# State products of two heads alternated, TensorE's front re-ordered, and 48 left-over rows of the shared expert as one gate-and-up operand

## The diff under test

It has three parts.

- The state products (`y_of`): the three products of a unit are issued for head 0 and head 1 in turn. Before, all three of head 0 were followed by all three of head 1.
- The order of TensorE's front. The first convolution of unit 2 is put ahead of the scores of unit 1, its second ahead of the first squares. The product of the two output projections goes to banks 0 and 5, its operands lie in both halves of the partitions, and ScalarE copies it earlier. The third convolution of unit 3 comes before the first turned expert input; half-step 4 comes between the output of unit 2 and the squares of unit 3; the second turned expert input follows half-step 9 and no longer half-step 8, on ScalarE and VectorE too.
- The left-over chunk (number 1, `REST`): its 48 gate rows are columns 0 to 47 and its 48 up rows columns 64 to 111 of one operand of 128 columns, and its 48 down rows lie in partitions 64 to 111. A half-step of this chunk has three products of 256 columns in place of six. ScalarE writes zeros into partitions 0 to 63 and puts the Silu of the gate into partitions 64 to 127. The transfer that brings chunks 0 and 1 becomes four transfers.

```diff
-        mo_sb = cut(4, P)
+        mo_sb = cut(2, P)
...
-        mo_ps = bank[1][:, L:L + D * C].rearrange("p (d c) -> p d c", d=D)
+        mo_ps = (bank[0][:, L:L + C], bank[5][:, 0:C])
...
+        def parts(v, i):
+
+            return v.rearrange("p (k c) -> p k c", k=3)[:, 0::2, :] if i == REST else v
+
+        def staged_in(i):
+
+            return 16 * (i // PC // NSTAGE) + 16 + (3 * 16 if i // PC % NSTAGE == 0 else 0)
...
+            rest = REST * CH
+            sp.dma_start(w_stage[:, 0, 0:rest + HALF], wall_d[:, 0:rest + HALF]).then_inc(w_in[0], 16)
+            sp.dma_start(w_stage[:, 0, rest + HALF:rest + P], wall_d[:, rest + P:rest + P + HALF]).then_inc(w_in[0], 16)
+            for half in range(2):
+                sp.dma_start(w_stage[P - HALF - HALF * half:P - HALF * half, 0, rest + 2 * P:rest + 3 * P],
+                             wall_d[HALF * half:HALF * half + HALF, rest + 2 * P:rest + 3 * P]).then_inc(w_in[0], 16)
+            for i in range(1, NP):
...
-                pool.tensor_tensor(w_lo[:, at], staged(i), w_hi[:, at].bitcast(F32), ALU.subtract).then_inc(wlo_ready, 1)
+                pool.tensor_tensor(parts(w_lo[:, at], i), parts(staged(i), i), parts(w_hi[:, at].bitcast(F32), i), ALU.subtract).then_inc(wlo_ready, 1)
...
-            act.dma_start(mo_sb[0:HALF, :, :], mo_d).then_inc(mo_in, 16)
+            for d in range(D):
+                act.dma_start(mo_sb[d * HALF:d * HALF + HALF, :, :], mo_d[:, 2 * d:2 * d + 2, :]).then_inc(mo_in, 16)
...
-                act.wait_ge(w_in[i // PC % NSTAGE], 16 * (i // PC // NSTAGE) + 16)
+                act.wait_ge(w_in[i // PC % NSTAGE], staged_in(i))
                 if i >= NW:
                     act.wait_ge(down_done, i + 1 - NW)
-                act.activation(w_hi[:, w_at(i)], staged(i), ACT.Copy).then_inc(whi_ready, 1)
+                act.activation(parts(w_hi[:, w_at(i)], i), parts(staged(i), i), ACT.Copy).then_inc(whi_ready, 1)
...
             silus_cz(0)
+            act.wait_ge(mo_ready, 1)
+            for d in range(D):
+                act.activation(mo_w[:, d, :], mo_ps[d], ACT.Copy, scale=cols[:, GN[d]:GN[d] + 1]).then_inc(mo_copied, 1)
             high_parts(1)
             silus_xb(1)
             high_parts(2)
...
-            act.wait_ge(mo_ready, 1)
-            act.wait_ge(dtall_ready, 1)
-            for d in range(D):
-                act.activation(mo_w[:, d, :], mo_ps[:, d, :], ACT.Copy, scale=cols[:, GN[d]:GN[d] + 1]).then_inc(mo_copied, 1)
...
-                act.activation(s_t[i % 2][:, 0:L], half_ps[i][:, 0:L], ACT.Silu).then_inc(half_s, 1)
+                gate = half_ps[i][:, 0:L]
+                if i % SPLIT == REST:
+
+                    act.activation(s_t[i % 2][0:HALF, 0:L], gate[0:HALF, :], ACT.Copy, scale=0.0)
+                    act.activation(s_t[i % 2][HALF:P, 0:L], gate[0:HALF, :], ACT.Silu).then_inc(half_s, 1)
+                else:
+                    act.activation(s_t[i % 2][:, 0:L], gate, ACT.Silu).then_inc(half_s, 1)
...
-                if i == 8:
+                if i == 9:
                     keep_x2(1)
                     experts_high(1)
-                if i == 9:
+                if i == 10:
                     score_sigmoid()
...
-                dve.tensor_tensor(a_t[i % SPLIT][:, s * L:s * L + L], half_ps[i][:, L:2 * L], s_t[i % 2][:, 0:L], ALU.mult).then_inc(half_a, 1)
+                up = half_ps[i][:, 0:L] if i % SPLIT == REST else half_ps[i][:, L:2 * L]
+                dve.tensor_tensor(a_t[i % SPLIT][:, s * L:s * L + L], up, s_t[i % 2][:, 0:L], ALU.mult).then_inc(half_a, 1)
...
             half_hidden(8)
+            half_hidden(9)
             experts_low(1)
-            half_hiddens(9, SPLIT)
+            half_hiddens(10, SPLIT)
...
-                if u == U - 1:
-                    pe.wait_ge(mo_copied, D)
...
+                src, one, both = (0, 0, P) if d == 0 else (1, P, 0)
+                first = slice(0, L) if d == 0 else slice(P, LB)
+                last = slice(L, LB) if d == 0 else slice(0, P)
+
+                def head(h):
+                    return y_ps[u][HD * h:HD * h + HD, :], lmask[u][:, h, :]
+
                 for h in range(NHD):
-                    o = y_ps[u][HD * h:HD * h + HD, :]
-                    m = lmask[u][:, h, :]
-                    src, one, both = (0, 0, P) if d == 0 else (1, P, 0)
-                    m0 = m[:, 0:L] if d == 0 else m[:, P:LB]
-                    m1 = m[:, L:LB] if d == 0 else m[:, 0:P]
-                    pe.matmul(o[:, one:one + P], xdt[u][:, src, h, :], m0[:, one:one + P], start=True, stop=True)
-                    pe.matmul(o[:, both:both + P], xdt[u][:, src, h, :], m0[:, both:both + P], start=True, stop=False)
-                    ins = pe.matmul(o[:, both:both + P], xdt[u][:, 1 - src, h, :], m1, start=False, stop=True)
+                    o, m = head(h)
+                    pe.matmul(o[:, one:one + P], xdt[u][:, src, h, :], m[:, first][:, one:one + P], start=True, stop=True)
+                for h in range(NHD):
+                    o, m = head(h)
+                    pe.matmul(o[:, both:both + P], xdt[u][:, src, h, :], m[:, first][:, both:both + P], start=True, stop=False)
+                for h in range(NHD):
+                    o, m = head(h)
+                    ins = pe.matmul(o[:, both:both + P], xdt[u][:, 1 - src, h, :], m[:, last], start=False, stop=True)
                 ins.then_inc(y_ready, 1)
...
-            pe.wait_ge(mo_in, 16)
+            pe.wait_ge(mo_in, D * 16)
             for d in range(D):
-                ins = pe.matmul(mo_ps[:, d, :], mo_sb[0:HALF, 2 * d, :], mo_sb[0:HALF, 2 * d + 1, :], start=True, stop=True)
+                part = here[d][0]
+                ins = pe.matmul(mo_ps[d], mo_sb[part, 0, :], mo_sb[part, 1, :], start=True, stop=True)
             ins.then_inc(mo_ready, 1)
...
             scores_of(0)
+            pe.wait_ge(mo_copied, D)
             proj_c(1)
             tokens_of(1)
+            conv(2, 0, xb_ps[2][:, 0:L])
             scores_of(1)
             y_of(0)
             y_of(1)
             spread(2)
             spread(3)
-            conv(2, 0, xb_ps[2][:, 0:L])
+            conv(2, 1, xb_ps[2][:, L:2 * L]).then_inc(xb_ready, 1)
             squares_of(0)
             out_of(0)
             squares_of(1)
             out_of(1)
-            conv(2, 1, xb_ps[2][:, L:2 * L]).then_inc(xb_ready, 1)
             gates(1)
             proj_c(2)
             proj_xb(3)
...
-                for kind in range(2):
+                for kind in range(1 if p == REST else 2):
...
             pe.wait_ge(msq_ready, D)
+            proj_c(3)
             experts_input(0)
-            proj_c(3)
             tokens_of(2)
...
             half_steps(2, 4)
             squares_of(2)
             out_of(2)
+            half_step(4)
             squares_of(3)
             out_of(3)
-            half_steps(4, 9)
+            half_steps(5, 10)
             experts_input(1)
-            half_step(9)
+            half_step(10)
             logits_of(1)
-            half_steps(10, SPLIT)
+            half_step(11)
```

More of the change, by code:

```diff
@@ L34 @@
 NC = SC + RC
+REST = SC - 1
 CH = 3 * P
@@ L301, in _ @@
             sp.dma_start(rows[:, ROW_OPB:ROW_END], rows_d[:, ROW_OPB:ROW_END].partition_broadcast(P).rearrange("p a c -> p (a c)")).then_inc(rows_in, 16)
-            for i in range(NP):
+            rest = REST * CH
[5 more added lines that the diff above has]
+            for i in range(1, NP):
                 if i >= NSTAGE:
```

## What the kernel has to compute

```python
def _mamba2(u, ...):                       # once per direction, on 64 of the 128 channels
    zxbcdt = u @ in_w.T
    xBC = silu(conv_b + sum(xp[:, k:k + l, :] * conv_w[:, k] for k in range(4)))
    dt = softplus(dt + dt_bias)
    # h = exp(dt * A) * h + dt*x B ;  y_t = h C
    y = (y + xh * D) * silu(z)
    return _rmsnorm(y, gnorm_w) @ outp_w.T
out = concat([out_f, out_b], -1) @ op_w.T + op_b          # x = x + (xn + out)
...
def _mlp(x, gw, uw, dw):
    return silu(x @ gw.T) * (x @ uw.T) @ dw.T
rw = _route(x, gate_w, gate_bias)          # sigmoid scores, 4 of 8 groups, top 8, normalised, x 2.5
routed = einsum('eth,te->th', vmap(_mlp)(Wg, Wu, Wd), rw)
out = routed + _mlp(x, Sg, Su, Sd)         # Sg, Su: [176, 128], Sd: [128, 176]
```

## The kernel as it stood

| | before |
|---|---|
| time, median of 3 (lowest to highest), us | 144.62 (144.51 to 144.63) |
| profiled execution: its own time / span of the slowest core, us | 144.6 / 142.9 |
| span of the 8 cores, us | 141.8 to 142.9 |
| TensorE matmul busy, us (share of the span) | 135.1 (95%) |
| VectorE busy | 118.4 (83%) |
| ScalarE busy | 96.7 (68%) |
| GpSimd busy | 96.3 (67%) |
| chain that ended last, by engine | PE 68%, DVE 14%, issue 6%, ACT 5%, POOL 4% |
| TensorE busy in 80 to 120 us | 40.0 |
| VectorE busy in 80 to 120 us | 40.0 |
| TensorE's waits after 60 us | 0.5 (0.3 for VectorE, 0.2 for GpSimd) |
| granted TensorE clock | 1.00 in every stretch |

### One profiled run, no edit

The page is one execution under the profiler, slowest core; times in us unless marked ns, Lnnn a source line. Parts: engine busy times, 40 slices in busy tenths (PEclk is TensorE's granted clock), DMA queues, the critical chain, the costliest instruction groups (busy, mean ns, idle before and its releaser), DMA issues.

```text
span 142.9 us, 2587 instructions; the slowest of 8 cores (141.8 to 142.9 us)
## 1 busy us (share of the span) xinstructions
PE 135.1 (95%) x719; PEld 111.3 (78%) x719; DVE 118.4 (83%) x275; ACT 96.7 (68%) x201; POOL 96.3 (67%) x139
## 2 busy tenths in 40 slices
PE   5989989999999899999999999999999999999991
PEld 4656868889889799868877888888888888888850
DVE  2582878778759539987999999999999999999962
ACT  0458785369367885577988887777877698766530
POOL 4479173844876980067669999879878978785340
PEclk9999999999999999999999999999999999999999
DMA  5788704300653350004403333343133000000002
GB/s 87 212 203 175 275 3 119 112 0 0 159 167 91 99 146 7 0 0 121 101 0 110 115 112 114 107 108 87 41 101 110 0 0 0 0 7 0 2 2 73
DMA packets 5393, 11.32 MB, mean 79 GB/s; under 512 B 834, under 2 KB 1858, under 8 KB 5378
## 3 DMA queue, kind: packets, MB, share of 16 engines
q1 hardware_dynamic: 4592, 10.36, 26.9%
q10 hardware_dynamic: 786, 0.79, 1.9%
HBM read 10.89 MB, written 0.26 MB: 78 GB/s over the span
## 4 chain that ended last, share of the span: by engine, by line
PE 68%; DVE 14%; issue 6%; ACT 5%; POOL 4%; POOLq 1%; DVEq 0%; ACTq 0%
PE bank L955 16%; PE bank L957 15%; PE bank L956 15%; PE bank L919 4%; PE bank L965 3%; PE bank L966 3%; DVE arena L737 3%; POOL arena L416 2%; DVE arena L904 2%; PE bank L1031 1%; DVE arena L842 1%; PE bank L1054 1%; POOL h_lo L426 1%; PE bank L997 1%; PE bank L1033 1%
## 5 line engine op out<-in xcount | busy, mean ns | idle before, releaser
L364 POOL TENSOR_TENSOR w_lo<-w_stage,w_hi 128x384 fp32r<-128x384 f32 x46 | 47.4, 1042 | 25.5 <-ACT w_hi L454 24.5
L955 PE MATMUL bank<-x_hi,w_hi 128*128 128x512 f32 (+1 forms) x116 | 41.1, 355 | 0.4 <-DVE arena L737 0.3
L956 PE MATMUL bank<-x_hi,w_lo 128*128 128x512 f32 (+1 forms) x116 | 40.0, 345 | 0.0
L957 PE MATMUL bank<-x_lo,w_hi 128*128 128x512 f32 (+1 forms) x116 | 40.0, 345 | 0.0
L587 ACT ACTIVATE h_hi<-arena 128x512 fp32r<-128x512 f32 x46 | 28.6, 632 | 14.2 <-DVE arena L904 11.5
L426 POOL TENSOR_TENSOR h_lo<-arena,h_hi 128x208 fp32r<-128x208 f32 x46 | 31.6, 699 | 7.3 <-ACT h_hi L587 7.0
L904 DVE TENSOR_TENSOR arena<-arena,bank 128x512 f32<-128x512 f32 x44 | 28.7, 674 | 0.0
L883 DVE TENSOR_TENSOR h_lo<-arena,h_hi 128x304 fp32r<-128x304 f32 x46 | 28.2, 637 | 0.3 <-ACT h_hi L587 0.3
L955 PEld LDWEIGHTS bank<-x_hi,w_hi 128*128 128x128 f32 x116 | 21.9, 189 | 4.1 <-issue 1.3
L842 DVE TENSOR_TENSOR arena<-bank,arena 128x512 f32<-128x512 f32 x34 | 23.0, 677 | 1.4 <-PE bank L957 1.4
L957 PEld LDWEIGHTS bank<-x_lo,w_hi 128*128 128x128 f32 x116 | 21.9, 189 | 2.7
(11 more groups left out here) (151 smaller groups left out, 171.2 us busy)
## 6 DMA issues: line engine op xcount, KB each, us to landing
w_stage<-in_wall SPq DMA_DIRECT2D x23, 384.0 KB, 3.5
arena<-in_wc SPq DMA_DIRECT2D x2, 256.0 KB, 5.7
arena<-in_wc SPq DMA_DIRECT2D x1, 384.0 KB, 7.9
arena<-in_wc ACTq DMA_DIRECT2D x1, 256.0 KB, 6.4
arena<-in_x SPq DMA_DIRECT2D x1, 128.0 KB, 2.4
arena<-in_x ACTq DMA_DIRECT2D x1, 128.0 KB, 3.2
arena<-in_wc ACTq DMA_DIRECT2D x1, 128.0 KB, 5.2
arena<-in_mo ACTq DMA_DIRECT2D x1, 128.0 KB, 9.2
```

The source lines that it names most:

```text
L364: pool.tensor_tensor(w_lo[:, at], staged(i), w_hi[:, at].bitcast(F32), ALU.subtract).then_inc(wlo_ready, 1)
L955: pe.matmul(o, wk[0], hi, start=first, stop=False)
L956: pe.matmul(o, wk[1], hi, start=False, stop=False)
L957: return pe.matmul(o, wk[0], lo, start=False, stop=final)
```

## On the chip

The kernel now needs 0.96% less time.

The changed kernel takes 143.22 us (median of 4, 143.07 to 143.4) against 144.62 us before: a ratio of 0.9904, 95% interval 0.9886 to 0.9921, or 1.4 us less (1.1 to 1.6).

The account below looks back on a forecast made before the run. The prediction took TensorE to bound the kernel, unless VectorE held it back. Its terms, 1.2 + 0.6 + 0.7 + 0.5 = 3.0 us, less a third, gave 2.0 us saved: 142.6 us, range 141.4 to 143.9.

Parts of the forecast that it names:

- the premise: Whole kernel: TensorE, busy 135.1 of 142.9 us, is the bound, so time taken out of its front should arrive at the end.
- the reservation: After 60 us: VectorE, which has hardly a wait there either, might hold back the time gained on TensorE.
- The state products: 0.4 us a unit: TensorE's front: alternating the heads saves 0.4 us per unit, 1.6 for four, about 0.4 lost to the second unit's mask: 1.2.
- The wait of 0.62 us ahead of the scores: TensorE's front, ahead of the second unit's scores: a convolution half that has to run anyway fills the wait, 0.6 us gained.
- holes further on, 0.5: TensorE's front: expert half-steps moved ahead of the last squares and the second turned input fill some 0.5 us of holes.
- The left-over chunk, 0.7: Half-steps of that chunk: three products fewer for each sequence, 0.36 us per three, 0.7 us saved in all.
- One more half-step ahead of the second turned input: Start of the router's chain: one more half-step in front of it on three engines, about 0.4 us against the gain.
- ScalarE's added activations and the four transfers: Left-over chunk: two more activations on ScalarE and first weights in four transfers, named as counting against the gain, without a size.
- the way to a slower kernel: Late split transfers make in-order ScalarE delay the second unit's activations, router's chain late too: 145.2 us; slower given 0.06.
- The third taken off for VectorE: Long stretch: VectorE waits for TensorE only 1.4 us, so a third comes off the summed gain, leaving 2.0 us.
- the sum of 3.0 us: TensorE's total gain: state products 1.2, filled wait 0.6, left-over chunk 0.7 and filled holes 0.5 us.

## Looking back

### Why the prediction was right in direction and range, and where it failed

The forecast was 142.6 us (141.4 to 143.9); the kernel takes 143.22, 1.4 us less than before. The direction and the range held, the gain was about two thirds of the forecast, and the premise under it was wrong.

**The main cause.** The state products of two heads, issued in turn, and a shorter first part of TensorE's program let the second sequence reach its router earlier: VectorE's norm ahead of it comes 34.8 us after TensorE's first time-step products in place of 36.4, on each of the eight cores. From that norm to TensorE's last group of products it takes 92.7 us before and after: a chain of norm, sigmoid with its table load, GpSimd's sums and VectorE's routing, and then VectorE's own stream, carry the gain to the end and add nothing. Alternation alone makes the kernel 0.82 us faster (143.88 us), the left-over chunk alone 0.32 (144.44 us). The rest, from the new order, was not run by itself: 0.25 us by the times, 0.44 at the norm by the traces.

**The premise: TensorE bounds the kernel, so time taken from its front arrives, unless VectorE holds it back.** It failed, and the reservation was the case. The forecast read it from 95% busy time and 0.5 us of waits after 60 us. With 0.72 us of TensorE work added behind the second router logits the changed kernel took 143.21 us, with 0.68 us added in the long stretch 142.98 us: both free. With one 512-column product added to VectorE in the same long stretch it took 143.70 us, and the last TensorE group came 0.49 us later (mean of eight cores) for the 0.60 us that such a product takes. Both engines show 40.0 us busy in the 40 us from 80 to 120; these counts do not tell which one sets the pace, the added work does. The Trainium skill, "Perfetto Trace Analysis", section "Identifying the Most-Contended Engine", says that matmul busy share does not show how near TensorE is to its limit, and that for VectorE the share is a fair measure. The runs agree: TensorE was counted as full and had 0.7 to 0.8 us of room, VectorE was counted as full and had about 0.1. That section has TensorE judged by the share of its weight loads instead, and would have the engine of the highest share optimised first. In the trace weight loads have 78% of the span and 33.1 of the 40 us, VectorE 84% and 40.0, so this points to VectorE, as the runs do.

**The state products: 0.4 us a unit, one unit's gain lost to its mask, 1.2 in all.** The loss was right: the second unit waited 0.24 us for VectorE's mask. The size was not: a unit gives 0.28 us (1.08 to 0.80), three give 0.84, and alone the alternation measured 0.82. The forecast took the overlap of the old order for an overlap at the seam of the two heads alone. The timeline of before has the starts of the second head's first product (21.85 and 22.01) ahead of the start of the first head's third (22.07), so a good part was overlapped already. Six products one after the other would take 1.3 us, an estimate from the 0.22 us of a single product of 128 columns; the old order took 1.08 to 1.12.

**The wait of 0.62 us ahead of the scores, 0.6 gained, and holes further on, 0.5.** This is where the largest part of the missing gain is: 1.1 us were forecast and 0.44 reached the norm. The wait was filled as foreseen, by a convolution half, and hid all 0.87 us of it: by the gates of the second sequence TensorE was that much further ahead. By the squares of the second sequence's first unit 0.63 us of it was left, by the norm 0.44 (all by difference, as the order was not run alone). One hole was tested: with half-step 4 moved back, the hole ahead of the squares was 0.44 us again and the kernel took 143.20 us, the same. A filled hole moves work forward; it helps only if the engine that then gets its input earlier is the one that sets the end. Behind the logits, time that TensorE had gained came back as waiting: its wait for VectorE there grew from 0.3 to 1.0 us.

**The left-over chunk, 0.7.** It gave 0.32 us alone. The products do cost 0.12 us each, but only the first sequence's three lie ahead of the router's chain; the second sequence's three lie behind it.

**One more half-step ahead of the second turned input, 0.4 lost.** Not on the chain. The logits did gain less (0.99 us where the norm gained 1.37 in the same two traces), but the sigmoid has to wait for ScalarE's table load, which started 1.38 us earlier, and so hid it. The Trainium skill, "ScalarE: Activation LUTs", section "What ACT_TABLE_LOAD costs", gives 1283 ns for the load; the trace agrees with 1.28 us. The same section adds about 1380 ns of draining for each switch; here the load begins at 47.05, where the activation before it ends (46.65 + 0.39), and the next activation starts at 48.35, so no such time is seen, and the measurement decides.

**ScalarE's added activations and the four transfers.** In the changed kernel they cost nothing that shows: ScalarE's first weight split, which needs the four transfers, started at 17.60 us with no wait listed before it, and the way to a slower kernel (145.2 us, a price without a working) did not occur. With the left-over chunk alone in the old order, the second activation held VectorE up, and the first routing reduction came 8.03 us after the norm in place of 7.87; in the changed kernel it comes after 7.86.

**The third taken off for VectorE.** The forecast did see that VectorE has hardly a wait in the long stretch and took a third off the sum of 3.0 us. About half should have gone. It treated as a discount what was the bound itself. Counted at VectorE's norm ahead of the second router, the alternation is worth 0.82 us, the left-over chunk 0.35 and the order 0.44, 1.6 in all. Without the discount the sum gives 141.6 us, 1.6 below the measured time. The third was not worked out from anything, so that it brought the forecast nearer was luck in its size.

### What to carry to other kernels

When two engines are both counted as full over the same stretch, the busy counts do not say which sets the pace, and a chain of waits that runs through one of them is not proof. Add a known piece of work to each in turn: the one that is free has slack, the one that comes back at the end is the bound. Before summing what a change saves, find the chain that the end hangs on and count only what lies ahead of it; of the TensorE work that lay behind it here nothing was got. Count distances from an event that the change cannot move: here the start of a core's work varied by more than a microsecond, and the distances by hundredths. Products that write different halves of the partitions should be issued in turn, but count first how much of the overlap the old order has.

### What the runs showed of the hardware that was not expected

- A pair of fp32 products of 64 output partitions each, in different halves, costs 0.22 us in turn (the second of a unit's three pairs, to the next start), the same as one product of 128 columns by itself. The Trainium skill, "TensorE: Matmul & The Clock Gate", section "Part 3: Packing small matmuls — row/col tiling", says that outputs placed at separate partition groups run at the same time in the array; the trace agrees.
- In the old order the second head's first product started (21.85 and 22.01) before the first head's third (22.07), although it stands behind it in the program. The same section says that matmuls start strictly in order; the recorded starts of this trace differ from that. The ends of matmuls are modelled in these records, and no run here shows what else could explain the starts.
- TensorE's slack of 0.7 to 0.8 us in a stretch of 75 us leaves no idle time in the stretch itself. It shows only as distances of 0.74, 0.99 and 1.11 us in place of 0.68 between its last groups, and the kernel before has nearly the same (0.78, 0.99, 1.10).
- With 0.68 us of TensorE work added in the long stretch the eight cores come from the norm to the last group 0.16 us sooner (92.56 us in place of 92.72), not later. Why is open.
- The eight cores start TensorE's first time-step products anywhere from 8.5 to 9.9 us into their spans, but from there to the second sequence's norm they agree within 0.05 us in every run.
